# New orders in the routing stage: the packed tile packed in halves, scored and weighed at other places

### What does this kernel compute?

```python
n = layernorm(x)
q, k, v = n @ Wq.T, n @ Wk.T, n @ Wv.T
a = softmax(where(adj.T, q @ k.T, -1e30), axis=1)      # rows without neighbours give 0
x = x + where(adj.T, a, 0) @ v
n = layernorm(x)
p, i = top_k(softmax(n @ W_router), 2); p = p / p.sum(-1)
x = x + sum over experts e of combine[:, e] * (relu(n @ W1[e] + b1[e]) @ W2[e] + b2[e])
```

### Which lines change?

The packed tile's pack is done in two halves of 16 row tiles, ranks 0 between them, and within a half the small and the wide matmul of a tile follow each other. Ranks 1 come before the packed query. On DVE, `deviation_of` is split into `variance_of` and `spread_of`; quarter 3's sums and variance are followed by score_more, then route 2, then quarter 3's spread, then route 3. On ACT the square root is a function of its own, and the exponentials and diagonals stand between quarter 3's root and quarter 3's rows. On TensorE the first half of the weighing stands between logits 3 and ranks 3, the second half behind ranks 3. POOL's and SP's programs are as before.

```diff
+            def variance_of(q, b):
+                dve.wait_ge(mv_ready, q * QT + QT)
+                dve.tensor_scalar(rs2[:, b, 2], mv2[:, b, :, 1], EPS, None, ALU.add).then_inc(var_ready, 1)
+
             def deviation_of(q, b):
+                variance_of(q, b)
+                spread_of(q, b)
+
+            def spread_of(q, b):
                 k = [0]
                 def step(ins):
                     k[0] += 1
                     ins.then_inc(dev_step, 1)
                     dve.wait_ge(dev_step, q * MEASURE + k[0])
-                dve.wait_ge(mv_ready, q * QT + QT)
-                mean, var = mv2[:, b, :, 0], mv2[:, b, :, 1]
+                mean = mv2[:, b, :, 0]
                 r, r_r, v = rs2[:, b, 0], rs2[:, b, 1], rs2[:, b, 2]
-                dve.tensor_scalar(v, var, EPS, None, ALU.add).then_inc(var_ready, 1)
                 dve.wait_ge(std_ready, q + 1)
...
             ask(0)
             route(1, 1)
             measure(2, 0)
-            measure(3, 1)
+            for u in range(0, QT, 2):
+                sums_of(3 * QT + u, 1)
+            variance_of(3, 1)
+            score_more(0, 0)
             route(2, 0)
-            score_more(0, 0)
+            spread_of(3, 1)
             route(3, 1)
...
+            def weigh_more(n, c):
+                wait_alone(pe, more_diag, n * KR + KR)
+                for k in range(KR):
+                    last = pe.matmul(psY[:, c * P:(c + 1) * P], nbr[:, k, c * P:(c + 1) * P], diag[:, k, :],
+                                     start=(k == 0), stop=(k == KR - 1))
+                if c == CC - 1:
+                    last.then_inc(more_yps, 1)
+
             def more_round(n):
-                wait_alone(pe, more_diag, n * KR + KR)
                 for c in range(CC):
-                    for k in range(KR):
-                        last = pe.matmul(psY[:, c * P:(c + 1) * P], nbr[:, k, c * P:(c + 1) * P], diag[:, k, :],
-                                         start=(k == 0), stop=(k == KR - 1))
-                last.then_inc(more_yps, 1)
+                    weigh_more(n, c)
+                project_more(n)
+
+            def project_more(n):
                 wait_alone(pe, more_yT, n + 1)
                 for k in range(CC):
                     last = pe.matmul(psQ[:, C:2 * C], yT_sb[:, k, :], wvT[:, k, :], start=(k == 0), stop=(k == CC - 1))
                 last.then_inc(more_z, 1)
-            def pack_tile(j):
-                for t in range(NT):
+            def pack_part(j, a, z):
+                for t in range(a, z):
                     if t % XL == 0:
                         wait_alone(pe, in_ready, j * 4 + t // XL + 1)
                     pe.matmul(psK, oh_in[:, t, :], place16[:, t, :], start=(t == 0), stop=(t == NT - 1))
-                for t in range(NT):
                     last = pe.matmul(codes[:, 0, :], oh_in[:, t, :], masks_all[:, t, :], start=(t == 0), stop=(t == NT - 1))
-                last.then_inc(in_ps, 1)
+                if z == NT:
+                    last.then_inc(in_ps, 1)
+
+            def pack_tile(j):
+                pack_part(j, 0, NT)
...
             logits(0, 0)
-            pack_tile(0)
+            pack_part(0, 0, NT // 2)
             ranks_of(0)
+            pack_part(0, NT // 2, NT)
             logits(1, 1)
+            ranks_of(1)
             query_packed(0)
-            ranks_of(1)
             logits(2, 0)
             ranks_of(2)
             logits(3, 1)
+            weigh_more(0, 0)
             ranks_of(3)
-            more_round(0)
+            weigh_more(0, 1)
+            project_more(0)
...
             def more_round(n):
+                weigh_more(n)
+                turn_more(n)
+
+            def weigh_more(n):
                 wait_alone(act, more_m, n + 1)
                 act.activation(p[:, 0, :], sm[:, 0, :], ACT.Exp, bias=run[:, 2:3], accum_out=run[:, 3:4]).then_inc(more_p, 1)
                 act.activation(run[:, 4:5], run[:, 0:1], ACT.Exp, bias=run[:, 2:3]).then_inc(more_p, 1)
                 wait_alone(act, more_p, n * 2 + 2)
                 for k in range(KR):
                     act.activation(diag[:, k, :], ident[:], ACT.Copy, scale=p[:, 0, k:k + 1]).then_inc(more_diag, 1)
+
+            def turn_more(n):
                 wait_alone(act, more_yps, n + 1)
                 act.copy(yT_sb[:].rearrange("p k c -> p (k c)"), psY[:, 0:C]).then_inc(more_yT, 1)
...
-            def route(q, b):
+            def root(q, b):
                 act.wait_ge(var_ready, q + 1)
                 act.activation(rs2[:, b, 0], rs2[:, b, 2], ACT.Sqrt).then_inc(std_ready, 1)
+
+            def route(q, b):
                 act.wait_ge(norm_ready, q + 1)
                 act.wait_ge(xg_free, q + 1)
                 for u in range(QT + 2):
...
             act.sem_inc(lg_ready, 1)
+            root(0, 0)
             route(0, 0)
+            root(1, 1)
             route(1, 1)
             query_packed(0)
+            root(2, 0)
             route(2, 0)
+            root(3, 1)
+            weigh_more(0)
             route(3, 1)
-            more_round(0)
+            turn_more(0)
```

### What does the profiler show before the change?

One profiled execution on the slowest core, in us unless ns is written; L12 is line 12 of the kernel. 1 busy time (PEld: TensorE's weight loads), 2 busy tenths in 40 slices (PEclk: granted clock), 3 DMA queues, 4 the chain that ended last, 5 costly groups with the idle time before them and its releaser, 6 DMA issues.

```text
span 868.2 us, 22858 instructions
## 1 busy us (share of the span) xinstructions
PE 705.0 (81%) x6398; PEld 640.5 (74%) x6399; DVE 574.5 (66%) x2058; ACT 455.6 (52%) x1286; POOL 426.1 (49%) x482
## 2 busy tenths in 40 slices
PE   2549999999987704461899999999999999999994
PEld 1448888888877404450798998889889899898993
DVE  8745766667866667526676866758676766766554
ACT  2636556655565303332556656556555656556563
POOL 2077777777750287775144343343334334444443
PEclk9559999999997755565899999999999999999997
DMA  9884345541211023566532231422333142122121
GB/s 291 265 214 120 86 110 143 134 124 46 79 43 49 27 84 100 162 228 226 185 109 74 95 122 56 150 79 89 115 118 107 61 158 73 51 73 62 53 64 34
DMA packets 89587, 96.73 MB, mean 111 GB/s; under 512 B 10427, under 2 KB 78533, under 8 KB 89404
## 3 DMA queue, kind: packets, MB, share of 16 engines
q1 hardware_dynamic: 70860, 61.46, 24.1%
q0 software_dynamic: 18672, 34.66, 12.5%
HBM read 82.25 MB, written 30.33 MB: 130 GB/s over the span
## 4 chain that ended last, share of the span: by engine, by line
PE 36%; issue 6%; DMA 5%; DVE 4%; POOL 2%; DVEq 1%; ACT 1%; POOLq 0%; SPq 0%; ACTq 0%
PE psE L1426 11%; PE psH L1415 6%; PE psH L1417 6%; PE psH L1416 6%; PE psE L1428 5%; DMA acc<-out,tok_next 4%; PE psX L1402 2%; POOL out L586 1%; DVE y_out L1122 1%; DMA out<-y_out,tok_now 1%; DVE h_lo L1146 1%; DVE x_lo L1100 0%; ACT x_hi L1617 0%; POOL acc L577 0%; DMA x_in<-expert_in 0%
## 5 line engine op out<-in xcount | busy, mean ns | idle before, releaser
L1631 ACT ACTIVATE z_all<-psH,b1T 128x256 f32<-128x256 f32 x296 | 142.6, 482 | 161.3 <-PE psH L1417 160.6
L1426 PE MATMUL psE<-w_parts,h_hi 128*128 128x512 f32 x552 | 209.6, 406 | 2.6 <-DVE h_lo L1146 1.9
L502 POOL DMA_INDIRECT nbr<-xn_rows,idx x160 | 165.0, 1031 | 83.7 <-issue 81.3
L1146 DVE TENSOR_TENSOR h_lo<-z_all,h_hi 128x256 fp32r<-128x256 f32 x296 | 122.7, 424 | 83.6 <-ACT h_hi L1632 82.9
L1415 PE MATMUL psH<-x_hi,w_hi 128*128 128x256 f32 (+1 forms) x592 | 166.1, 281 | 11.1 <-issue 7.6
L1417 PE MATMUL psH<-x_hi,w_lo 128*128 128x256 f32 (+1 forms) x592 | 165.8, 280 | 0.0
L1416 PE MATMUL psH<-x_lo,w_hi 128*128 128x256 f32 (+1 forms) x592 | 165.6, 280 | 0.0
L1428 PE MATMUL psE<-w_parts,h_lo 128*128 128x256 f32 x552 | 154.9, 281 | 0.0
L1632 ACT ACTIVATE h_hi<-psH,b1T 128x256 fp32r<-128x256 f32 x296 | 142.1, 480 | 0.0
L586 POOL DMA_INDIRECT out<-y_out,tok_now x74 | 77.2, 1043 | 114.3 <-DVE y_out L1122 98.2
L1415 PEld LDWEIGHTS psH<-x_hi,w_hi 128*128 128x128 f32 x592 | 112.2, 190 | 22.6 <-issue 15.0
(11 more groups left out here) (335 smaller groups left out, 1168.5 us busy)
## 6 DMA issues: line engine op xcount, KB each, us to landing
w_raw<-in_L_ffn_W SPq DMA_DIRECT2D x16, 1024.0 KB, 5.4
x_in<-expert_in SPq DMA_DIRECT2D x38, 260.0 KB
adj_even<-in_adj SPq DMA_DIRECT2D x4, 2048.0 KB
late<-in_adj SPq DMA_DIRECT2D x4, 2048.0 KB
x_all<-in_x SPq DMA_DIRECT2D x4, 1024.0 KB, 9.3
xn_rows<-z_all SPq DMA_DIRECT2D x4, 1024.0 KB
out<-x_all SPq DMA_DIRECT2D x4, 1024.0 KB, 4.9
expert_in<-pad_row SPq DMA_DIRECT2D x8, 390.0 KB, 4.8
```

Source lines behind the costliest of these rows:

```text
L502: pool.indirect_dma_start(nbr[:, u * K + k, :], None, xn_rows, bass.IndirectOffsetOnAxis(ap=idx[:, u, k:k + 1], axis=0), bounds_check=ROW0 ...
L1146: dve.tensor_tensor(h_lo[:, hc, :], h_f[:, hc, :], h_hi[:, hc, :].bitcast(F32), ALU.subtract).then_inc(hl_ready, 1)
L1426: pe.matmul(psE[:, q, :], h_hi[:, hc, m], w2_parts[:, b, hc].rearrange("p s c -> p (s c)"), start=(hc == 0), stop=False)
L1631: act.activation(h_f[:, hc, :], psH[:, hc % 4, 0:T], ACT.Relu, bias=b1T[:, e * HC + hc:e * HC + hc + 1])
```

### What were the times without the change?

| | us |
|---|---|
| median of 3 runs (lowest, highest) | 870.7 (870.02, 871.3) |
| the profiled execution | 869.89 |
| its span, first to last instruction | 868.2 |
| busy: PE, DVE, ACT, POOL | 705.0, 574.5, 455.6, 426.1 |

### What happened to the run time?

Faster: a run takes 0.64% less time than it did.

The changed kernel took 865.43 us (median of 3; 863.62 to 865.89) against 870.7: ratio 0.9936 [0.9916, 0.9956]. Two later comparisons gave 863.74 against 869.81, 0.993 [0.9917, 0.9944], and 864.95 against 870.74, 0.9928 [0.9916, 0.9941]. The forecast was 864.2, in a range of 862.5 to 867.5. The profiled execution took 863.62 with a span of 861.9 (forecast 863.4 and 861.7).

What follows compares the result with a forecast made beforehand. The packed scatter at 406.16 waits for DVE, with POOL's queue 5 us ahead. POOL's queue becomes last: 402.3 - 2.7 = 399.6, 6.5 us sooner, so 870.7 becomes 864.2 us; range 862.5 to 867.5.

Steps and rivals of the forecast that it cites:

- What bounds the kernel: End of routing: the packed scatter at 406.16 waits for DVE, and POOL's own queue ends only 5 us ahead.
- Part 1: Pack in halves on PE: ranks 0 start 3.4 us sooner, at 288.3; POOL's first scatter at 292.5; DVE gains 2.0.
- the slower rival: Interleaved pack on PE: small and wide matmuls don't overlap, a pair takes 0.94 us, time 875.4; chance 0.07.
- Part 2: POOL's scatters beside DVE's long operations: of POOL's 3.4 us lead, 2.0 or 3.3 remains; the middle, 2.7, was taken.
- s: How many us sooner POOL comes out of its early scatters; forecast 2.7.
- Part 3: Ranks 1 ahead of the packed query on PE: 7.6 us of DVE's wait go, off the end's path.
- Part 4: Early scores and weights: 24 weighing matmuls take 5.4 us before ranks 3, POOL waits 0.8, L805 at 382.6 - s.
- 398.3 - s: Date at which the zeroed tails, for which POOL's sequencer holds, were to land; they start with placement 3.
- 2.3 us of its own instructions up to 399.8: POOL's sequencer behind the tails, before the packed scatter: 2.3 us were added, giving 400.6 - s.
- their loads are released by DVE [...] so they don't become late: First expert's weights: DVE, moving 8.0 us, more than the packed scatter, releases their loads, so no delay.
- DVE's code behind the tails: DVE's 4.01 us gap after the branch ends on the tails' account, DVE gains only 1.9, time 868.8; chance 0.08.

Runs made afterwards that it cites:

- both edits and the weights early: Changed kernel with POOL's reads ahead of scatter 3, the whole weighing behind ranks 2 and the first expert's weights loaded at about 328: 862.73 us, ratio to kernel before 0.9893.
- halves alone: Kernel before the change with only the pack in halves, ranks 0 between them: 865.51 us against 869.81, ratio 0.9953.

### Why was the prediction right, and where not?

- **What bounds the kernel.** Right: two limits 5 us apart, and both must move. The halves move both, POOL's queue by 4.1 us and DVE's end by 4.6, and POOL still waits 4.46 for DVE. The other orders without the halves move DVE alone, and what POOL does is last. Neither half of the change alone gives the 6.1 us.
- **Part 1.** Right in size, by luck: two errors in opposite directions nearly cancel. The clock rose 2.4 us sooner than assumed, and the ranks' input came at 287.95 (287.73 + 0.22 of L1014), not 287.2; the whole stretch ran about 0.8 later in that execution (the pack began at 282.27, before at 281.47). Pairs of 0.455 and 0.24 (forecast 0.465 and 0.246) refute the slower rival, whose pair was 0.94. With them falls, for this kernel, the rule quoted beside it from the Trainium skill (TensorE: Matmul & The Clock Gate, "The mechanism"): the loads of 0.10 to 0.15 us lie beside running matmuls. The lines above that rule in the same section also name a background buffer for weights as a way to load ahead; the prediction left this out.
- **Part 2.** The mechanism was right, the value not: s was 3.74, where 2.7 was taken between 2.0 and 3.3. The ninth scatter slipped through, which by the prediction gives 3.3; the rest is POOL's first scatter, 3.84 sooner where 3.4 was forecast. The middle of two outcomes was the one value that neither would give; "its lead is close to the one that passed" should have decided.
- **Part 3.** Right: off the path, shown by the kernel with that part alone (ratio 1.0001).
- **Part 4.** Right to 0.3 us up to L805: 5.28 us of weighing (5.4), POOL's wait 1.00 (0.8), L805 at 379.10 (382.6 - 3.74 = 378.9). DVE's chain from there to the end of L842 was taken as unchanged and is 0.9 us longer (18.3, before 17.4; 0.66 of it in the gap before L836); it ended at 397.4, still ahead of POOL. POOL's own queue was to end at 402.0 - s = 398.3; it ended at 398.18.
- **The step that failed: tails and loads.** "398.3 - s", that is 394.6 for the tails and 396.9 behind them, measured 396.6 and 399.55. The tails are 2.0 late. And the "2.3 us of its own instructions up to 399.8" end at POOL's second branch, not at the scatter: to the branch it took 2.1 us (396.6 to 398.7), and the 0.85 from there to the scatter had no term in the sum. And "their loads are released by DVE [...] so they don't become late": true, but the opposite was the cost. They move up 7.2 us (399.25 to 392.08), onto the tails and scatters, and the packed rows' last transfer lands in 2.59 to 3.76 us in the three traces of the changed kernel instead of 2.32; taking them away from there brought 2.32 back. The tails take 17.3 to 18.1 us instead of 16.4. In the profiled execution the extra microsecond of s (3.74 for 2.7) was spent on the tails and what stands behind them. That 399.55 equals the forecast 399.6 is therefore luck. Of the 6.61 us gained there the first tile keeps 6.40 (414.64 to 408.24). The three comparisons gained 5.3, 6.1 and 5.8 us where 6.5 were forecast; 6.5 lies within each of their intervals, so a shortfall is not shown.
- **The rival "DVE's code behind the tails"** (0.08): the gap before L836 is there in every trace, 4.50 to 5.55 us, 4.43 before. It does not end on the tails' account: it ended at 391.43, five microseconds ahead of them.

What stays open: why the tails take longer than the 16.4 us of before, and why the gap before L836 is longer. A busier DMA does not account for the gap: it was 4.50 where the engines' share was 0.99 to 1.01 (both edits and the weights early) and 5.00 where it was 0.50 to 0.95 (halves alone). POOL's gap of 0.43 behind its branch is the same at a share of 1.04 (changed kernel) and of 0.31 (both edits and the weights early).

### What carries over to other kernels?

Where two engines end within a few microseconds of each other, work out both ends, and expect a change of the later one alone to give their difference at most. A gain on an engine also moves the transfers that it releases: list these, and look at the share of the DMA engines where they will land. Follow a wait to the start of the work that it holds, not to the last branch before it. Where a quantity has two discrete outcomes, forecast one of them, not their mean.

### What did the runs show of the hardware?

- Loads of 128 columns hide beside matmuls on the same rows in an alternating stream: a pair of a 3-column and a 512-column bf16 matmul took 0.455 us at 1.2 GHz and 0.24 at 2.4.
- Beside four of DVE's 128x512 float32 operations with two inputs (2.50 us in all), two of POOL's indirect instructions took 1.41 and 1.50 us, 0.97 without. Beside one of 4.48 us on float16, an indirect instruction took 4.42; one begun 0.37 us ahead of that operation took 0.97.
- Issued while 2 MB of weights among other transfers kept the DMA engines almost full (a share of 0.86 to 1.08 in the two us around the issue or just before it), an indirect store took 2.6 to 4.0 us to land; with the weights out of the way, 2.3.
